# A transformer layer kernel: a new order of steps, normalisation moved from VectorE to GpSimd, and preparation put between the first two turns

### Which function is being tuned?

```python
x = L0_attn_a_x                                  # (32, 256, 128) float32
x = x + attn_a(layernorm(x))                     # 16 heads of 8, causal softmax
x = x + ffn(layernorm(x))                        # silu(x Wg) * (x Wu), times Wd; hidden 384
x = x + attn_b(layernorm(x))                     # 16 heads; three branches, mixed by a softmax gate
x = x + ffn(layernorm(x))                        # the same weights again

def layernorm(x): return (x - mean) / sqrt(var + eps)
def attn_b(x):                                   # cut
    q, k1, v1 = from low-rank projections with RMS norm and rotary embedding
    ks, vs = keys and values of the 32 best tokens (top_k of x @ w_imp)
    kw, vw = projections of x, rotary embedding
    a1 = causal softmax(q k1) v1 ; a2 = softmax(q ks) vs ; a3 = causal softmax(q kw) vw
    return (g0 * a1 + g1 * a2 + g2 * a3) @ w_proj
```

### What was edited?

Three things change. ORDER lists the same steps in another order; A_qk, for one, stands behind F0_out instead of between F0_h:1 and F0_h:2. The last part of each of the four layer normalisations, the subtraction of the mean and the multiplication by the reciprocal deviation, is done by GpSimd right after it has computed that reciprocal, instead of by VectorE; VectorE now waits ahead of its statistics until the normalisation before has been written. And the clearing of buffers, which VectorE and GpSimd did behind A_norm of turn 0, and the scaling of weights, which VectorE did behind A_v of turn 0, are now all done by VectorE between turns 0 and 1.

```diff
@@ -64,17 +64,17 @@
 
 
 ORDER = steps("""
-    B_krope B_v:0 A_norm B_qn:0 B_q:0 B_qn:1 A_t:0 B_out A_t:1 A_xT F1_norm B_krT B_q:1 A_t:2 B_kn:0 B_rank
-    B_w:0 F1_xT A_t:3 A_t:4 B_vw:0 B_v:1 F1_h:0 A_t:5 B_kn:1 B_max1:0 B_vw:1 B_max1:1 F1_h:1 B_keep B_wn:0 B_q:2
-    B_max1:2 A_t:6 B_pos B_max1:3 B_q:3 F1_h:2 B_sel B_max1:4 B_wn:1 B_max1:5 B_gate F1_out B_max1:6 B_max1:7
-    B_ks A_t:7 A_t:8 B_max1:8 B_max1:9 B_w:1 B_max1:10 B_ksT B_max1:11 B_vs A_pv:0 A_t:9 B_m1 B_max3:0 B_soft
-    B_s2T:0 A_t:10 B_w:2 A_t:11 B_max3:1 B_t1:0 B_s2T:1 B_max3:2 B_w:3 B_t1:1 B_max3:3 A_pv:1 A_v B_max3:4 A_o
-    B_max3:5 B_t1:2 B_t1:3 B_max3:6 B_t1:4 A_yT B_t1:5 A_out B_max3:7 B_pv1:0 B_max3:8 F0_norm B_pv1:1 B_t1:6
-    B_t1:7 B_max3:9 B_max3:10 A_x F0_xT B_sm1:0 B_sm1:1 B_t1:8 B_t1:9 B_s2:0 B_max3:11 F0_h:0 B_n2:0 B_t1:10
-    B_t1:11 B_m3 F0_h:1 A_qk F0_h:2 B_pv1:2 B_t3:0 B_t3:1 B_s2:1 B_sm1:2 F0_out B_t3:2 B_pv1:3 B_t3:3 B_norm
-    B_t3:4 B_pv3:0 B_n2:1 B_sm1:3 B_t3:5 B_sm3:0 B_t3:6 B_pv3:1 A_max:0 A_max:1 B_t3:7 A_max:2 B_sm3:1 B_t3:8
-    A_max:3 A_max:4 B_pv3:2 A_max:5 B_sm3:2 A_max:6 B_xT A_max:7 B_p2:0 B_small A_max:8 B_p2:1 B_rms B_t3:9
-    A_max:9 B_t3:10 B_t3:11 B_imp B_pv2:0 B_nT A_max:10 A_max:11 B_pv2:1 B_pv3:3 A_m B_sm3:3
+    B_vw:0 B_v:0 B_krope B_qn:0 A_norm B_q:0 B_krT B_out B_kn:0 F1_norm B_q:1 B_v:1 B_rank A_t:0 B_w:0 F1_xT
+    A_t:1 B_qn:1 B_vw:1 F1_h:0 B_max1:0 A_t:2 A_t:3 B_kn:1 B_max1:1 A_t:4 B_pos B_q:2 F1_h:1 B_max1:2 B_wn:0
+    B_q:3 B_max1:3 B_sel F1_h:2 B_wn:1 B_max1:4 B_max1:5 B_gate F1_out B_max1:6 B_max1:7 B_ks A_t:5 B_max1:8
+    B_max1:9 A_t:6 B_w:1 A_t:7 A_t:8 B_max1:10 B_max1:11 A_pv:0 A_t:9 A_xT B_m1 B_max3:0 B_soft B_max3:1 A_t:10
+    B_vs B_ksT A_t:11 B_max3:2 B_w:2 B_t1:0 B_max3:3 B_max3:4 B_t1:1 B_t1:2 B_w:3 B_max3:5 B_pv1:0 A_pv:1 B_t1:3
+    B_sm1:0 B_t1:4 B_t1:5 A_o B_max3:6 B_pv1:1 B_max3:7 A_yT B_t1:6 A_out F0_norm B_max3:8 B_t1:7 B_t1:8 B_sm1:1
+    B_max3:9 B_keep B_t1:9 B_pv1:2 B_s2T:0 F0_xT B_sm1:2 B_max3:10 B_s2T:1 B_max3:11 F0_h:0 F0_h:1 B_t1:10
+    F0_h:2 B_t1:11 B_m3 B_s2:0 F0_out B_n2:0 B_norm A_qk B_pv1:3 A_v B_t3:0 B_t3:1 B_t3:2 B_s2:1 B_t3:3 B_sm1:3
+    B_t3:4 B_n2:1 B_pv3:0 B_t3:5 B_sm3:0 B_t3:6 A_max:0 A_max:1 B_pv3:1 A_max:2 B_sm3:1 B_t3:7 A_max:3 A_max:4
+    B_t3:8 A_max:5 A_max:6 B_pv3:2 A_max:7 A_max:8 A_x B_xT B_sm3:2 B_small A_max:9 B_p2:0 B_p2:1 B_t3:9 B_t3:10
+    B_rms B_imp A_max:10 B_pv2:0 B_t3:11 A_max:11 B_nT B_pv2:1 B_pv3:3 A_m B_sm3:3
 """)
 
 _HEADS = dict(A_max=1, B_max1=1, B_max3=1, B_s2=1)
@@ -1056,28 +1056,26 @@
             dve.memset(spare[:, 2:3], 0.0).then_inc(s["dve_used"], AHEAD["dve_used"])
             dve.wait_ge(s["dve_used"], AHEAD["dve_used"])
 
-            def clear_rows():
-
-                for rows in (k1T, kwT):
+            def prepare_rest():
+
+                for rows in (k1T, kwT, qT):
                     ins = dve.memset(rows[SB:P, :, :], 0.0)
                 ins.then_inc(s["set_dve"], 1)
                 dve.wait_ge(s["set_dve"], 2)
-
-            def prepare_rest():
-
-                for keys in (k1T, kwT):
-                    dve.memset(keys[SB:SB + 1, :, :], 1.0)
-                dve.wait_ge(s["set_pool"], 4)
+                dve.memset(wkv_all[0:QL, :, :, :], 0.0)
+                for data in (x3, negs_b, osum, x2_old):
+                    dve.memset(data[:, :, :], 0.0)
+                dve.wait_ge(s["set_pool"], 1)
                 dve.wait_ge(s["rest_loaded"], 16 * len(REST))
                 for n, (_, dst) in enumerate(INTEGER):
                     dve.tensor_scalar(dst[:, :], w_int[n], FFN_SCALE, None, ALU.mult)
                 dve.tensor_scalar(wq[:, :, :, :], wq[:, :, :, :], gcol[0:QL, 0:1], None, ALU.mult)
                 dve.tensor_scalar(wkv[:, :, :, :], wkv[:, :, :, :], gcol[QL:P, 0:1], None, ALU.mult)
                 dve.tensor_scalar(wsmall[:, KR:GT], wsmall[:, KR:GT], 1.0 / H, None, ALU.mult)
+                for keys in (k1T, kwT):
+                    dve.memset(keys[SB:SB + 1, :, :], 1.0)
                 dve.tensor_scalar(wimp_all[:, :], wimp_all[:, :], wimp[:, 0:1], None, ALU.mult).then_inc(s["set_dve"], 1)
                 dve.wait_ge(s["set_dve"], 3)
-
-            in_first_turn = {"A_norm": clear_rows, "A_v": prepare_rest}
 
             def turn(i):
                 chain = [0]
@@ -1099,7 +1097,8 @@
 
                     dve.wait_ge(*at(i, *emptied(name, n)))
 
-                def norm(name, x, dst):
+                def norm(name, x):
+                    dve.wait_ge(*at(i, "xn", begun("xn", (name, 0))))
                     for tb in range(TB):
                         ins = dve.bn_stats(stats[:, tb, :], x[:, tb, :])
                     then(ins)
@@ -1108,11 +1107,6 @@
                         ins = dve.bn_aggr(mv[:, tb, :], stats[:, tb, :])
                     then(ins)
                     dve.tensor_scalar(var[:, 0:TB], mv[:, :, 1], LN_EPS, None, ALU.add).then_inc(s["var"], 1)
-                    dve.wait_ge(*at(i, "rstd", done("rstd", name)))
-                    for tb in range(TB):
-                        ins = dve.tensor_scalar(dst[:, tb, :], x[:, tb, :], mv[:, tb, 0:1], rstd[:, tb:tb + 1],
-                                                ALU.subtract, ALU.mult)
-                    ins.then_inc(s["xn"], 1)
 
                 def maxima(name, m, dst, first):
 
@@ -1211,7 +1205,7 @@
 
                 def a_norm(_):
                     dve.wait_ge(*at(i, "x_loaded", 16))
-                    norm("A_norm", x0, xn_a)
+                    norm("A_norm", x0)
 
                 def a_qk(_):
 
@@ -1234,7 +1228,7 @@
                     add_out("A_out", x0_old, x1)
 
                 def f0_norm(_):
-                    norm("F0_norm", x1, xn)
+                    norm("F0_norm", x1)
 
                 def f0_out(_):
                     if ("B_keep", 0) in walk.order:
@@ -1243,7 +1237,7 @@
 
                 def f1_norm(_):
                     dve.wait_ge(*at(i, *emptied("B_out")))
-                    norm("F1_norm", x3, xn_f)
+                    norm("F1_norm", x3)
 
                 def f1_out(_):
                     dve.wait_ge(*at(i, "stored", 0))
@@ -1258,6 +1252,7 @@
                 def b_rms(_):
 
                     dve.wait_ge(*at(i, *emptied("B_small")))
+                    dve.wait_ge(*at(i, "xn", begun("xn", ("B_rms", 0))))
                     for j, (c0, c1) in enumerate(((0, QL), (QL, KR))):
                         for tb in range(TB):
                             then(dve.tensor_tensor_reduce(work[:, 0:c1 - c0], small[:, tb, c0:c1], small[:, tb, c0:c1],
@@ -1334,7 +1329,7 @@
                     A_m=a_m,
                     A_o=a_o,
                     A_out=a_out, F0_norm=f0_norm, F0_h=lambda c: hidden(0, c), F0_out=f0_out,
-                    B_norm=lambda _: norm("B_norm", x2, xn_b), B_gate=b_gate, B_soft=b_soft, B_rms=b_rms, B_krope=b_krope,
+                    B_norm=lambda _: norm("B_norm", x2), B_gate=b_gate, B_soft=b_soft, B_rms=b_rms, B_krope=b_krope,
                     B_q=lambda g: turn_group("B_q", g), B_w=lambda g: turn_group("B_w", g),
                     B_max1=lambda g: maxima("B_max1", g, negs_b, SB),
                     B_rank=b_rank, B_pos=b_pos, B_ks=b_ks,
@@ -1347,11 +1342,11 @@
                 for name, n in walk.order:
                     if name in part_of:
                         part_of[name](n)
-                    if i == 0 and name in in_first_turn:
-                        in_first_turn[name]()
                 walk.chain["dve_step"] = chain[0]
 
             for i in walk.first():
+                if i == 1:
+                    prepare_rest()
                 turn(i)
             for i in range(3, NSEQ):
                 turn(i)
@@ -1367,17 +1362,6 @@
             pool.memset(minus_half[:, :], -0.5).then_inc(s["set_pool"], 1)
             pool.wait_ge(s["set_pool"], 1)
 
-            def clear_rest():
-
-                for data in (osum, x3, negs_b, x2_old):
-                    ins = pool.memset(data[:, :, :], 0.0)
-                ins.then_inc(s["set_pool"], 1)
-                pool.wait_ge(s["set_pool"], 2)
-                pool.memset(wkv_all[0:QL, :, :, :], 0.0).then_inc(s["set_pool"], 1)
-                pool.wait_ge(s["set_pool"], 3)
-                pool.memset(qT[SB:P, :, :], 0.0).then_inc(s["set_pool"], 1)
-                pool.wait_ge(s["set_pool"], 4)
-
             def turn(i):
                 chain = [0]
 
@@ -1396,11 +1380,19 @@
                     pool.wait_ge(*at(i, "var", done("var", name)))
                     pool.tensor_tensor(rstd[:, 0:n], var[:, 0:n], minus_half[:, 0:n], ALU.pow).then_inc(s["rstd"], 1)
 
+                def normalise(name, n, x, dst):
+
+                    rsqrt(name, n)
+                    pool.wait_ge(*at(i, "rstd", done("rstd", name)))
+                    for tb in range(TB):
+                        ins = pool.tensor_scalar(dst[:, tb, :], x[:, tb, :], mv[:, tb, 0:1], rstd[:, tb:tb + 1],
+                                                 ALU.subtract, ALU.mult)
```

(9 more changed lines are left out.)

### Where does the old version spend its time?

One profiled execution on the slowest core, in us unless ns is written; L12 is line 12 of the kernel. 1 busy time (PEld: TensorE's weight loads), 2 busy tenths in 40 slices (PEclk: granted clock), 3 DMA queues, 4 the chain that ended last, 5 costly groups with the idle time before them and its releaser, 6 DMA issues.

```text
span 3510.6 us, 73435 instructions
## 1 busy us (share of the span) xinstructions
PE 3332.6 (95%) x29098; PEld 2405.7 (69%) x29162; DVE 2592.7 (74%) x5643; ACT 1724.2 (49%) x3366; POOL 848.9 (24%) x942
## 2 busy tenths in 40 slices
PE   3899999999999999999999999999999999999997
PEld 2566777666777676777676777667776667776775
DVE  5677777777777777777777777777777777777765
ACT  1354455554455554455554555544555544555553
POOL 1122222222222222222222222222222222222221
PEclk7899999999999999999999999999999999999999
DMA  3222121221221221221221222211212221212210
GB/s 74 46 41 36 35 50 41 48 40 32 39 50 41 45 39 26 50 47 44 42 39 29 50 45 43 44 36 32 50 42 46 40 37 34 50 41 48 39 33 18
DMA packets 190418, 145.86 MB, mean 42 GB/s; under 512 B 21344, under 2 KB 189280, under 8 KB 190080
## 3 DMA queue, kind: packets, MB, share of 16 engines
q1 hardware_dynamic: 159808, 125.71, 16.9%
q10 hardware_dynamic: 30272, 15.46, 3.3%
HBM read 9.51 MB, written 4.19 MB: 4 GB/s over the span
## 4 chain that ended last, share of the span: by engine, by line
PE 89%; DVE 3%; ACT 3%; issue 2%; DMA 1%; ACTq 1%; POOL 0%; SPq 0%; DVEq 0%; POOLq 0%
PE sk L576 22%; PE sq L560 9%; PE sq L563 6%; PE by_dve L628 5%; PE by_dve L592 5%; PE by_act L592 5%; PE sk L579 4%; PE by_act L635 3%; PE by_dve L648 3%; PE by_act L610 2%; PE by_dve L641 2%; PE by_dve L642 2%; ACT k1T L988 2%; PE by_act L740 2%; PE by_act L720 2%
## 5 line engine op out<-in xcount | busy, mean ns | idle before, releaser
L934 ACT ACTIVATE probs<-sk 128x512 f32<-128x512 f32 x1152 | 673.5, 597 | 791.9 <-PE sk L579 782.7
L1122 DVE TENSOR_REDUCE negs_b<-sq 128x2 f32<-128x512 f32 (+1 forms) x768 | 510.4, 685 | 119.5 <-PE sq L563 109.5
L1443 POOL TENSOR_TENSOR full<-full 128x512 f32<-128x512 f32 x256 | 325.4, 1271 | 789.8 <-DVE full L1195 789.8
L1143 DVE RECIPROCAL rb<-by_dve 128x256 f32<-128x256 f32 x256 | 445.0, 1749 | 65.4 <-PE by_dve L592 65.4
L576 PE MATMUL sk<-qT,kwT 128*128 128x128 f32 (+1 forms) x2048 | 414.8, 336 | 2.9 <-DMA qT<-shift_b 2.9
L576 PE MATMUL sk<-qT,k1T 128*128 128x128 f32 (+1 forms) x2048 | 400.5, 331 | 3.8 <-DMA qT<-shift_b 3.8
L563 PE MATMUL sq<-mask_q,ident_h 128*128 128x256 bf16 (+1 forms) x1152 | 362.3, 315 | 0.0
L579 PE MATMUL sk<-mask_k,ident_h 128*128 128x256 bf16 (+1 forms) x1152 | 356.4, 309 | 0.0
L576 PEld LDWEIGHTS sk<-qT,kwT 128*128 128x128 f32 x2048 | 307.5, 191 | 55.8 <-issue 18.4
L576 PEld LDWEIGHTS sk<-qT,k1T 128*128 128x128 f32 x2048 | 308.5, 191 | 50.5 <-issue 12.7
L1122 DVE TENSOR_REDUCE negs_a<-sq 128x2 f32<-128x512 f32 (+1 forms) x384 | 251.9, 682 | 90.6 <-PE sq L563 87.4
(11 more groups left out here) (214 smaller groups left out, 6328.3 us busy)
## 6 DMA issues: line engine op xcount, KB each, us to landing
qT<-full SPq DMA_DIRECT2D x256, 128.0 KB, 3.0
k1T<-shift_b SPq DMA_DIRECT2D x128, 256.0 KB, 5.2
kwT<-full SPq DMA_DIRECT2D x256, 128.0 KB, 3.0
qTa<-thirds ACTq DMA_DIRECT2D x96, 64.0 KB
kTa<-thirds ACTq DMA_DIRECT2D x96, 64.0 KB
qTa<-thirds SPq DMA_DIRECT2D x96, 64.0 KB
kTa<-thirds SPq DMA_DIRECT2D x96, 64.0 KB
x<-L_attn_a_x SPq DMA_DIRECT2D x32, 128.0 KB, 2.1
```

Of the source, the lines that this page charges most:

```text
L934: act.activation(probs[:, slot_of_probs(use["t"], g), t, :], sk[n % 2][:, :], ACT.Exp, scale=use["scale"]).then_inc(s["probs"], 1)
L1122: dve.tensor_reduce(dst[:, int(m % PIECES > 0), first + hs[0]:first + hs[-1] + 1], sq[n % 2][:, :].rearrange("p (j w) -> p j w", w=w), AX_ ...
L1143: empties(dve.reciprocal(rb[:, n % 2, :], b[:, 0:T]))
L1443: pool.tensor_tensor(products[:, :, 0, :], products[:, :, 0, :], products[:, :, 1, :], ALU.add)\
```

### What were the times without the change?

| what | value |
| --- | --- |
| time, median of 3 runs | 3513.74 us (3512.43 to 3515.41) |
| profiled execution: its time / its span | 3512.43 us / 3510.6 us |
| mean granted TensorE clock | 0.987 |
| TensorE matmul busy | 3332.6 us (95%) |
| TensorE weight load busy | 2405.7 us (69%) |
| VectorE busy | 2592.7 us (74%) |
| ScalarE busy | 1724.2 us (49%) |
| GpSimd busy | 848.9 us (24%) |
| chain that ended last | PE 89%; DVE 3%; ACT 3%; issue 2%; DMA 1% |

### What did the forecast say?

The prediction took TensorE, busy 95% of the span, to bound the kernel in steady state. It added 16 us for the turns, about 0 for normalisation and 10 for the start to 3513.7: about 3540 us, range 3495 to 3580.

### Did it help?

Change in run time: +4.2%.

The changed kernel took 3659.8 us (median of 4 runs, 3644.6 to 3678.2) against 3513.1 us (3510.8 to 3515.4): 1.042 times as long, 95% interval 1.037 to 1.047. The profiled execution took 3670.1 us, its span is 3668.3 us. Its runs spread over 0.9% (34 us), those of before over 0.1%.

The account below looks back on a forecast made before the run.

Parts of the forecast that it names:

- That it would be slower: Whole kernel: slower than before at chance 0.68, against faster at 0.22 and within 0.2% at 0.1.
- the wait that is the root of it: TensorE ahead of B_t3:2: a new wait of 2.5 us a turn, score bank about 6.2 us after A_qk, 3.7 us of work.
- the wait of 1.6 us for the hidden layer: TensorE in every steady turn: this wait of 1.6 us goes, because A_qk now stands behind F0_out.
- what the other waits gave back: TensorE's three recurring waits, for hidden layer, ScalarE eviction and score maxima: minus 2.6 us a turn.
- the sum of a steady turn: Steady turns: minus 2.6, plus 2.5 and some 0.6 us, giving plus 0.5 a turn, 16 us in 32 turns.
- Some 0.6 us of small new waits: TensorE in a steady turn: some 0.6 us for small new waits besides the one ahead of B_t3:2.
- the wait of 0.4 us for the score maxima: TensorE in every steady turn: this wait of 0.4 us goes, since more steps stand ahead of it.
- The normalisation on GpSimd, "about 0": Four normalisations: moving work to GpSimd frees VectorE, 74% busy, and lengthens four chains that have slack: about 0.
- The start, plus 10: Start of the run: about 25 us of preparation between turns 0 and 1, about 14 us come back: net plus 10.
- 25 us were forecast: Between turns 0 and 1: preparation alone on VectorE, with clears, small ones and scalings, about 25 us.
- these 14: Start: preparation leaves the stretch where TensorE waits 24.8 us for A_qk's stacks, and about 14 us come back.

### Why was the prediction wrong?

**Main cause.** The new order puts A_qk, whose six transfers keep ScalarE from all else for about 4 us, ahead of an eviction and an exponential, and TensorE has only some 3.5 us of other work until it needs the latter. TensorE then idles for 2.5 us in every turn ahead of B_t3:2 (76.2 us in 30 turns), waits again 10 us on, in about half of the turns, for the stacks that those transfers write, and directly behind 15 of the 30 first waits runs at the lower clock level. With the whole order put back the kernel took 3557.0 instead of 3659.8 us: the order carries 103 of the 147 us. With only A_qk put ahead of F0_out and B_sm1:3 ahead of B_t3:2 it took 3570.1: the places of these two steps carry 90 of them. Most of that is the clock. Over 29 turns this repair took 63.5 us from TensorE's busy time in the same matmuls (3000.9 against 3064.5) and 22.5 from its idle time.

**That it would be slower, and the wait that is the root of it: right.** The prediction named a wait of 2.5 us ahead of B_t3:2 from the rows of before alone: ScalarE issuing, then an eviction of 0.5 us and an exponential of 0.6, against the 3.7 us that the neighbouring steps give TensorE. It came at 2.5 us, and the wait of 1.6 us for the hidden layer went. With SyncE issuing instead of ScalarE the wait ahead of B_t3:2 was gone, so that ScalarE's issuing causes it is shown. But in the prediction this wait only cancelled what the other waits gave back, and what makes the loss large, the clock behind it, was not in it.

**The step that failed: the sum of a steady turn.** The prediction made it plus 0.5 us, 16 us in all; it was plus 4.7 (110.7 against 106.0), 136.9 us in 29 turns: 2.1 a turn of idle time and 2.6 of longer busy time. Two terms are behind this.

First, what else would wait. "Some 0.6 us of small new waits" came to 1.9 us a turn: about 0.7 a turn for the stacks of A_qk (22.3 us in some 30 turns), 0.7 for xn_f (19.6 us), 0.5 for the rotary products (13.6 us). And the wait of 0.4 us for the score maxima, which was forecast to go, stayed. With these the waits alone make plus 2.2 (minus 1.6 and 0.6, plus 2.5 and 1.9), and 2.1 were measured. The first reader of the stacks stands nearer to A_qk in the new order: it started 16.5 us behind it (median), waits included, against 17.7 before. The order is not all of this wait, though: with the normalisation on VectorE again and the same order it was 6.6 instead of 22.3 us, and why is open. The wait matters beyond its size, since it stands in series with the first one. With SyncE issuing all twelve transfers, TensorE saved 73.7 us ahead of B_t3:2 and lost 81.7 more at the stacks, and the kernel took 3702.7 us.

Second, the clock, for which the sum had no term. It took TensorE 77 us longer to run the same 29,098 matmuls, 74.8 of them in the 29 turns. A turn of the changed kernel without a fall has TensorE busy for 103.3 us, one of before for 103.0, and the mean of the changed kernel is 105.7; so about 2.3 us a turn, more than the waits, go with the clock. Four matmuls of 1.13 us took up to 2.08 in 15 of 30 turns, directly behind an idle stretch of 2.2 to 3.3 us; with 2.3 us of that stretch filled by matmuls that nobody reads they took 1.13 every time. Before, the longest recurring wait of TensorE was 1.5 us and the clock held, but the two steady turns in which that wait was over 2 us show the same. Three rows of the kernel before, all the same step:

```profile
937.97 1.60 PE L648 MATMUL by_dve<-wdown,hT 128*128 128x128 f32 x12 [1.51 <-DVE hT L1203]
1044.63 2.62 PE L648 MATMUL by_dve<-wdown,hT 128*128 128x128 f32 x12 [2.60 <-DVE hT L1203]
...
2317.42 2.27 PE L648 MATMUL by_dve<-wdown,hT 128*128 128x128 f32 x12 [2.29 <-DVE hT L1203]
```

With the order put back, three of 30 such waits were above 2.2 us, and the matmuls behind those three took 2.16 to 2.93 us instead of 1.60. So the price of the new wait could have been read ahead of time: replacing a wait of 1.5 us by one of 2.5 is not one microsecond. The Trainium skill, on the page "TensorE: Matmul & The Clock Gate", in its section on HAM oscillation, describes kernels whose TensorE waits for data between groups of matmuls and swings between the two clock levels; the traces here agree, with granted clocks of 1.00 and 0.50 within 5 us behind a wait of 1.91. The falls are not regular: in the other half of the turns the four matmuls behind the same wait of 2.5 us took 1.13 us. This may be the reason for the spread of 0.9% between runs, which no run isolates.

**The normalisation on GpSimd, "about 0": too low, and small.** The row of the instruction in the changed kernel (minimum, median and maximum ns):

```profile
L1388 POOL TENSOR_SCALAR xn_f<-x,mv,rstd x66: 792/799/1000, 151.7 to 3655.2; 128x128 f32<-128x128 f32 x66
```

VectorE took 345 ns for it. This normalisation is thus 0.9 us longer on its two instructions, and with the new order it has no slack ahead of F1_xT: 0.7 us a turn. With VectorE doing this part again the kernel took 3649.8 us, 10 less, which the spread of 34 us between the changed kernel's runs does not resolve; in the two profiled executions the 29 turns took 3179.2 against 3210.6 us, all of the difference idle time. The Trainium skill, on the page "GPSIMD Engine Reference", section 4.1, calls one-input elementwise work on GpSimd roughly line-rate and two-input work about half as fast as on VectorE; this instruction has one tensor input and took 2.3 times as long as on VectorE, so the measurement decides.

**The start, plus 10: near in size, partly by luck.** The first matmul of turn 1 came at 75.35 instead of 61.36 us, 14.0 later. TensorE waited 28.2 us in one piece for the preparation, where 25 us were forecast, and A_max:0, the first step that reads the stacks, came 11.2 us sooner, where 14 were. But the prediction gave these 14 to the preparation leaving that stretch, and most of them come without that. With the start alone as before, A_max:0 came at 35.09, against 33.98 in the changed kernel and 45.17 before; with the order alone as before it came at 35.27. Beside the other two changes the new preparation thus gave back 1.1 us and held turn 1 up by 24.1 (51.24 against 75.35). The kernel with the start as before took 3626.5 us, 33 less, with a spread of 32 us between its runs. A wait for the stacks in turn 1, 15.7 us instead of 7.2, was not in the forecast; it comes with the order, since it is 15.7 with the old start too and 7.35 with the old order. With it the steady part began 22.7 us late.

Order, start and normalisation put back one at a time give back 103, 33 and 10 us, 146 of 147. The runs of the changed kernel and of the one with the old start lie over 30 us apart, so that so close a sum may be chance and does not show that the three parts simply add.

### What carries over to other kernels?

When a step moves, look in two directions: what now stands behind it in the list of the engine that it blocks (here 4 us of transfer issues ahead of an exponential), and how far off the first reader of its result is; if one late step causes two waits, taking away the first only feeds the second. Price a new idle stretch of a saturated TensorE by what the clock did behind stretches of that length in the trace at hand, not by its length alone. And after moving a step, read again who waits two steps further: the repair with one step too many moved (B_s2:1 too put ahead of B_t3:2) took 3605.7 us instead of 3570.1, with a new wait of 2.2 us ahead of B_t3:4.

### What did the runs show of the hardware?

- Filling an idle stretch with matmuls that nobody reads kept the clock at its upper level behind it (1.13 us every time, against 1.13 to 2.08), but the time gained was met by the next wait, and the kernel was no faster (3668.5 us).
- Waits of TensorE for probs that add up to 64.2 us in 59 pieces, none above 1.7 us, went with a mean clock of 0.991; 76.2 us in 30 pieces of about 2.5 went with 0.974. The same matmuls of 29 turns kept TensorE busy for 3000.9 us in the first kernel and 3064.5 in the second.
- Moving six transfers of 64 KB from ScalarE's queue to SyncE's took 4 us a turn of issuing off ScalarE. The last one was issued 1.4 us later, and yet the reader of the stacks started 15.8 us behind A_qk, against 17.0 in the turns in which it waited before.
- A clear of a single partition, 1x4096 float32, takes VectorE 3.47 us, as long as one of 32 partitions, with 0.8 to 0.9 us idle ahead of each such clear.
